# An attention and feed-forward block for 16 batches: half of each group's Ln and Sigmoid, squares and weighing move up half a step

### Which function is being tuned?

```python
Xn = (X - mu) / sqrt(var + 1e-5)
Q, K, V, G = split(Xn @ W_in.T + b_in)           # per head, 4 x 8 columns
sq = q2 + k2.T - 2 * Q @ K.T                     # 256 x 256 per batch and head
dist = sqrt(maximum(sq, 0))
W = (1e-4 + dist) ** (-2)
A = W / (1e-4 + sum(W)) @ V
a = X + (G * A) @ W_out.T + b_out
x = layernorm(X + a)
lhs_scale = max(abs(x), 1e-12) / 127             # per row; rhs_scale per column
x = layernorm(x + (int8(x / lhs_scale) @ int8(rhs / rhs_scale)) * lhs_scale * rhs_scale)
```

### What does the change do?

In step s ScalarE takes units 2 and 3 of group s-1 and units 0 and 1 of group s, where it took all four units of group s-1. GpSimd squares chunks 4 to 7 of group s-1 and 0 to 3 of group s. TensorE weighs batch 1 of group s-2 and batch 0 of group s-1; the first part of the output rows is that of group s-2, the second that of group s-3. The Sqrt of ScalarE for the rows (`deviations`) stands last in its step. Steps 0 and 1 have orders of their own, and step 1 has its first `split` ahead of the squares. Ln, Sigmoid and squares count through all 32 units and 64 chunks. VectorE squares chunks 55, 57, 59 and 61, ScalarE chunk 62, GpSimd the other 59; before, VectorE had four, ScalarE three and GpSimd 57. The drain has a new order on every engine and holds two units in place of four. The orders of the DMA queue and of steps 0 and 1 of TensorE and VectorE are left out of the diff here, and so are the drains of those two; the old lines of the step functions stand in the kernel above.

```diff
--- before.py
+++ after.py
...
-        LAST = {w_pool: (0, 2, 4), w_dve: (1, 3), w_act: (5, 6, 7)}
-
-        BY_VECTOR = {NG - 2: (3, 7)}
+        BY_VECTOR = (55, 57, 59, 61)
+        BY_SCALAR = (62,)
+        CHUNKS = 2 * UNITS
+        VECTOR_VG = (2, 3, 4, 5, 6, 7)
+
+        def squared_by(c):
+
+            before = sum(i <= c for i in BY_VECTOR), sum(i <= c for i in BY_SCALAR)
+            if c in BY_VECTOR:
+                return w_dve, before[0]
+            if c in BY_SCALAR:
+                return w_act, before[1]
+            return w_pool, c + 1 - sum(before)
 
...
+            def step(s):
+                p, g = (s + 1 < NG, (s + 1) * GB)
+                if s == 0:
+                    normalise_ahead(2)
+                    normalise_ahead(3)
+                    normalise_ahead(4)
                     split(g)
+                    normalise_ahead(5)
+                    normalise_ahead(6)
+                    square(8 * s)
+                    normalise_ahead(7)
                     split(g + 1)
+                    square(8 * s + 1)
+                    square(8 * s + 2)
+                    square(8 * s + 3)
+                elif s == 1:
+                    split(g)
+                    square(8 * s - 4)
+                    square(8 * s - 3)
+                    square(8 * s - 2)
+                    square(8 * s - 1)
+                    split(g + 1)
+                    square(8 * s)
+                    square(8 * s + 1)
+                    square(8 * s + 2)
+                    square(8 * s + 3)
+                else:
+                    if p:
+                        split(g)
+                    square(8 * s - 4)
+                    square(8 * s - 3)
+                    square(8 * s - 2)
+                    if p:
+                        split(g + 1)
+                    square(8 * s - 1)
+                    if s >= 3:
+                        negative_bias(s - 3, F_MAIN[s % 2])
+                    square(8 * s)
+                    square(8 * s + 1)
+                    square(8 * s + 2)
+                    square(8 * s + 3)
 
             split(1)
+            pool.wait_ge(rstd_ok, 2)
+            all_steps(step)
+            square(60)
+            square(63)
 
...
-            def square_last(c):
-                act.wait_ge(sig_ok, (NG - 1) * UNITS + c // 2 + 1)
-                a = wts[1][:, c * CHUNK:(c + 1) * CHUNK]
+            def square(c):
+                act.wait_ge(sig_ok, c // 2 + 1)
+                a = wts[c // CHUNKS % 2][:, c % CHUNKS * CHUNK:(c % CHUNKS + 1) * CHUNK]
                 nc.scalar.activation(a, a, ACT.Square).then_inc(w_act, 1)
 
-            def ln(t, w, n):
-                act.wait_ge(sq_ok, t * (GB * PAIRS) + 4 * (n + 1))
-                a = w[:, n * UNIT:(n + 1) * UNIT]
+            def ln(unit):
+                act.wait_ge(sq_ok, 4 * (unit + 1))
+                a = wts[unit // UNITS % 2][:, unit % UNITS * UNIT:(unit % UNITS + 1) * UNIT]
                 nc.scalar.activation(a, a, ACT.Ln, scale=LN_SCALE).then_inc(ln_ok, 1)
 
-            def sig(t, w, n):
-                act.wait_ge(ln_ok, t * UNITS + n + 1)
-                a = w[:, n * UNIT:(n + 1) * UNIT]
+            def sig(unit):
+                act.wait_ge(ln_ok, unit + 1)
+                a = wts[unit // UNITS % 2][:, unit % UNITS * UNIT:(unit % UNITS + 1) * UNIT]
                 nc.scalar.activation(a, a, ACT.Sigmoid, scale=-0.5, bias=SIG_BIAS).then_inc(sig_ok, 1)
 
...
+            def step(s):
+                p = s + 1 < NG
+                if s == 0:
                     evict_xT(act, by_scalar, s + 1, 0)
                     qk_evict(s + 1, 0)
+                    ln(4 * s)
+                    sig(4 * s)
                     evict_xT(act, by_scalar, s + 1, 1)
+                    ln(4 * s + 1)
                     qk_evict(s + 1, 1)
+                    sig(4 * s + 1)
+                elif s == 1:
+                    ln(4 * s - 2)
+                    evict_xT(act, by_scalar, s + 1, 0)
+                    ln(4 * s - 1)
+                    qk_evict(s + 1, 0)
+                    sig(4 * s - 2)
+                    sig(4 * s - 1)
+                    ln(4 * s)
+                    ln(4 * s + 1)
+                    evict_xT(act, by_scalar, s + 1, 1)
+                    sig(4 * s)
+                    qk_evict(s + 1, 1)
+                    sig(4 * s + 1)
+                else:
+                    ln(4 * s - 2)
+                    ln(4 * s - 1)
+                    if p:
+                        evict_xT(act, by_scalar, s + 1, 0)
+                    ln(4 * s)
+                    if s >= 4:
+                        normalise_out(s - 4, F_MAIN[s % 2], s - 3)
+                    if p:
+                        qk_evict(s + 1, 0)
+                    ln(4 * s + 1)
+                    sig(4 * s - 2)
+                    if p and 2 * s + 2 not in VECTOR_VG:
+                        evict_vg(act, by_scalar, s + 1, 0)
+                    if p:
+                        evict_xT(act, by_scalar, s + 1, 1)
+                    sig(4 * s - 1)
+                    if p:
+                        qk_evict(s + 1, 1)
+                    sig(4 * s)
+                    sig(4 * s + 1)
+                    if p and 2 * s + 3 not in VECTOR_VG:
+                        evict_vg(act, by_scalar, s + 1, 1)
+                    deviations(s - 2, F_MAIN[s % 2])
 
...
-            all_steps(act, fill, step)
-            ln(NG - 1, wts[(NG - 1) % 2], 0)
-            ln(NG - 1, wts[(NG - 1) % 2], 1)
-            ln(NG - 1, wts[(NG - 1) % 2], 2)
-            ln(NG - 1, wts[(NG - 1) % 2], 3)
-            deviations(NG - 3, F_MAIN[1])
-            sig(NG - 1, wts[(NG - 1) % 2], 0)
-            sig(NG - 1, wts[(NG - 1) % 2], 1)
+            all_steps(step)
+            ln(4 * NG - 2)
             normalise_out(NG - 4, F_MAIN[0], NG - 3)
-            sig(NG - 1, wts[(NG - 1) % 2], 2)
+            ln(4 * NG - 1)
+            sig(4 * NG - 2)
+            evict_sums(act, by_scalar, NG - 1, 0, A_LAST[0])
             evict_oT(act, by_scalar, NG - 2, F_MAIN[0])
-            square_last(5)
-            sig(NG - 1, wts[(NG - 1) % 2], 3)
-            evict_sums(act, by_scalar, NG - 1, 0, A_LAST[0])
+            sig(4 * NG - 1)
+            evict_oT(act, by_scalar, NG - 1, F_LAST[0])
             last_deviation(F_MAIN[1], 1, 1)
             last_deviation(F_MAIN[0], 0, 2)
-            square_last(6)
-            evict_oT(act, by_scalar, NG - 1, F_LAST[0])
-            square_last(7)
+            square(62)
+            evict_sums(act, by_scalar, NG - 1, 1, A_LAST[1])
             last_deviation(F_LAST[0], 0, 3)
-            evict_sums(act, by_scalar, NG - 1, 1, A_LAST[1])
             evict_oT(act, by_scalar, NG, F_LAST[1])
             last_deviation(F_LAST[1], 0, 4)
             last_deviation(F_MAIN[0], 1, 5)
+            last_deviation(F_LAST[0], 1, 6)
             normalise_out(NG - 2, F_MAIN[0], NG - 2)
-            last_deviation(F_LAST[0], 1, 6)
             last_deviation(F_LAST[1], 1, 7)
             normalise_out(NG - 1, F_LAST[0], NG - 1)
             normalise_out(NG, F_LAST[1], NG)
...
+            def step(s):
...
+                else:
+                    distances(s, 0, 0, 2)
+                    weigh(s - 2, 1, 0, 2, A_MAIN[1])
+                    distances(s, 0, 2, 4)
+                    if p:
+                        x_transpose(s + 1, 0)
+                    weigh(s - 2, 1, 2, 4, A_MAIN[1])
+                    distances(s, 0, 4, 6)
+                    if s >= 3:
+                        q_transpose(s - 3, part_2)
+                    if p:
+                        project_qk(s + 1, 0)
+                    distances(s, 0, 6, 8)
                     tokens_first(s - 2, 1, A_MAIN[1])
+                    if p:
+                        head_sums(s + 1, 0)
+                    if s >= 3:
+                        feed_forward(s - 3, part_2)
+                    distances(s, 1, 0, 2)
+                    if p:
+                        project_vg(s + 1, 0)
+                    o_transpose(s - 2, part_1)
+                    distances(s, 1, 2, 3)
+                    weigh(s - 1, 0, 0, 2, A_MAIN[0])
+                    if p:
+                        x_transpose(s + 1, 1)
+                    weigh(s - 1, 0, 2, 4, A_MAIN[0])
+                    if p:
+                        project_qk(s + 1, 1)
+                    distances(s, 1, 3, 5)
+                    tokens_first(s - 1, 0, A_MAIN[0])
+                    distances(s, 1, 5, 6)
+                    if p:
+                        head_sums(s + 1, 1)
+                    project_out(s - 2, part_1)
+                    distances(s, 1, 6, 8)
+                    if p:
+                        project_vg(s + 1, 1)
 
...
+            def step(s):
...
+                else:
+                    clamps(s, 0, 0, 1)
+                    if f:
+                        inverses(s - 3, part_2)
+                        dve.wait_ge(inv_ok, s - 2)
```

(196 more changed lines are left out.)

355 lines of the change are left out of this document (99 added, 256 removed).

### What does the profiler show before the change?

How to read it: one execution, slowest core, us unless ns; L and a number is a source line. 1 busy time by engine, 2 the same in 40 slices (tenths; PEclk the granted TensorE clock), 3 DMA queues, 4 the chain that set the end, 5 groups by cost and what they waited for, 6 DMA issues and landing times.

```text
span 431.2 us, 6012 instructions
## 1 busy us (share of the span) xinstructions
PE 322.8 (75%) x2216; PEld 170.1 (39%) x2216; DVE 311.5 (72%) x691; ACT 312.0 (72%) x230; POOL 310.3 (72%) x163
## 2 busy tenths in 40 slices
PE   1588699868799798689769985997797865826850
PEld 0233344323344464345345543543353523322530
DVE  6685466645386669968986899589759996296776
ACT  1324344958597769978997999899799997745603
POOL 5419774199979996999899979989996892083000
PEclk9999999999788699969966999799579776565975
DMA  7133565707566273608264626462644110000001
GB/s 223 34 124 115 155 199 187 164 5 185 143 138 173 46 202 79 169 19 202 52 176 119 150 74 166 116 151 85 156 131 112 49 53 0 26 24 0 27 0 49
DMA packets 35510, 46.13 MB, mean 107 GB/s; under 512 B 2719, under 2 KB 27555, under 8 KB 33104
## 3 DMA queue, kind: packets, MB, share of 16 engines
q1 hardware_dynamic: 34954, 45.50, 39.8%
q10 hardware_dynamic: 528, 0.26, 0.2%
HBM read 30.54 MB, written 15.20 MB: 106 GB/s over the span
## 4 chain that ended last, share of the span: by engine, by line
PE 36%; DVE 25%; ACT 16%; issue 10%; POOL 5%; DMA 4%; SPq 2%; ACTq 0%; DVEq 0%; POOLq 0%
PE av_ps L858 8%; DVE wts L1077 7%; ACT wts L649 7%; PE sq_ps L822 6%; PE pm L802 4%; PE pm L782 4%; DMA kop<-parts 3%; PE fm L887 3%; ACT wts L654 3%; DVE wts L1147 2%; PE av_ps L763 2%; POOL wts L508 2%; PE fm L888 2%; PE pm L792 1%; PE fm L763 1%
## 5 line engine op out<-in xcount | busy, mean ns | idle before, releaser
L508 POOL TENSOR_TENSOR wts<-wts 128x2048 f32<-128x2048 f32 x54 | 194.8, 3640 | 19.7 <-ACT wts L654 19.7
L1077 DVE TENSOR_SCALAR wts<-sq_ps 128x1024 f32<-128x1024 f32 x128 | 152.9, 1217 | 68.8 <-PE sq_ps L822 68.5
L649 ACT ACTIVATE wts<-wts 128x4096 f32<-128x4096 f32 x32 | 114.5, 3614 | 1.0 <-DVE wts L1077 1.0
L654 ACT ACTIVATE wts<-wts 128x4096 f32<-128x4096 f32 x32 | 114.7, 3612 | 0.1
L822 PE MATMUL sq_ps<-qop,kop 78*128 78x256 bf16 x512 | 93.2, 327 | 18.8 <-DVE wts L1077 12.5
L858 PE MATMUL av_ps<-wts,vg 128*9 128x256 f32 x960 | 74.7, 467 | 4.3 <-DVE o L1093 2.6
L822 PEld LDWEIGHTS sq_ps<-qop,kop 78*128 78x128 bf16 x512 | 50.9, 113 | 56.2 <-DVE wts L1077 23.6
L802 PE MATMUL pm<-w_vg,xnT 128*128 128x256 f32 x64 | 33.3, 616 | 20.5 <-DVE rest L1059 20.5
L858 PEld LDWEIGHTS av_ps<-wts,vg 128*9 128x9 f32 x960 | 27.3, 106 | 43.4 <-issue 28.1
L525 POOL CAST parts_sb<-rest 128x768 bf16<-128x768 f32 x30 | 24.7, 824 | 26.0 <-DVE rest L1059 25.0
L782 PE MATMUL pm<-xnT,w_qk 128*128 128x256 f32 x64 | 28.8, 541 | 3.7 <-ACT xnT L301 3.7
(11 more groups left out here) (167 smaller groups left out, 426.3 us busy)
## 6 DMA issues: line engine op xcount, KB each, us to landing
qop<-parts SPq DMA_DIRECT2D x15, 576.0 KB
kop<-parts SPq DMA_DIRECT2D x45, 192.0 KB
parts<-parts_sb SPq DMA_DIRECT2D x32, 192.0 KB, 2.3
vg<-vg_stage SPq DMA_DIRECT2D x16, 272.0 KB, 2.2
vg<-vg SPq DMA_DIRECT2D x8, 544.0 KB, 9.6
xres<-in_L_attn_X SPq DMA_DIRECT2D x8, 256.0 KB, 8.9
out<-z SPq DMA_DIRECT2D x7, 256.0 KB, 2.3
xin<-xn SPq DMA_DIRECT2D x12, 128.0 KB, 2.4
```

Of the source, the lines that this page charges most:

```text
L508: nc.gpsimd.tensor_tensor(a, a, a, ALU.mult).then_inc(w_pool, n)
L649: nc.scalar.activation(a, a, ACT.Ln, scale=LN_SCALE).then_inc(ln_ok, 1)
L654: nc.scalar.activation(a, a, ACT.Sigmoid, scale=-0.5, bias=SIG_BIAS).then_inc(sig_ok, 1)
L1077: nc.vector.tensor_scalar(wts[u][:, at:at + PAIR], sq_ps[p % 2][:, :], SQ_FLOOR, None, ALU.max).then_inc(sq_ok, 1)
```

### What were the times without the change?

| quantity | before |
|---|---|
| time, median of 3 runs | 433.32 us (431.82 to 433.33) |
| the profiled execution's own time | 433.13 us |
| its span | 431.2 us |
| TensorE clock granted, mean | 0.854 of full speed |
| TensorE matmul busy | 322.8 us (75%) |
| VectorE busy | 311.5 us (72%) |
| ScalarE busy | 312.0 us (72%) |
| GpSimd busy | 310.3 us (72%) |

### Faster or slower?

The edit saved 8.7% of the run time.

| quantity | before | after |
|---|---|---|
| time, median | 432.57 us (429.99 to 433.33, 4 runs) | 393.09 us (390.98 to 394.61, 4 runs) |
| span of the profiled execution | 431.2 us | 391.2 us |
| TensorE clock granted, mean | 0.854 | 0.891 |
| ScalarE busy | 312.0 us (72%) | 316.8 us (81%) |
| GpSimd busy | 310.3 us (72%) | 316.3 us (81%) |

The ratio is 0.913, 95% interval 0.909 to 0.917: faster by 8.7%, about 39 us. The forecast was 408 us with a range of 396 to 425.

What follows compares the result with a forecast made beforehand. The prediction held that no single engine sets the pace: four engines with about 310 us of work each take turns. Its terms summed as 433.3 - 14 - 7 - 8 + 4 = 408 us, 80% range 396 to 425.

Steps and rivals of the forecast that it cites:

- the drain: Stretch from the last Ln table load: 14.2 us of work and another 7 us of waits or other work come off.
- the fill: Step 1: split put first, squares fill GpSimd's idle time; 8 us of the 13.3 us gained.
- the two ends: Start and end of the kernel: the change acts only there, taking no work out of the steps of about 42.1 us.
- The tail behind the last ScalarE square: End of the kernel: the 23.8 us from the last ScalarE square to the end of the span stay.
- The price of ScalarE's closer coupling to VectorE's clamps: Six steps: ScalarE works on same-step clamps, VectorE meets its Sqrt after the next step's first clamp; 0.7 us each, 4 us.
- the rival of +6 us for each step: Six steps: closer coupling stalls each by 6 us, eating the 29 us and more; about 440 us, slower 0.10.

### Why the direction was right and the size wrong

The main cause of the 39 us is that half a step of work left the drain, the stretch from the last clamp to the end, and that step 2 begins earlier. The drain lost two units of Ln and Sigmoid with the squares, weighing and rows that follow them, and fell from 79.3 to 51.2 us, 28.1 of the 40.0 us of span. Step 2 began 10.6 us earlier, most of it because GpSimd's first split of step 1 (a part of what prepares the operands of step 2) no longer stands behind two squares that wait for a Sigmoid: with that alone changed in the kernel before, step 2 began 7.3 us earlier. The two units were taken up by steps 0 and 1, where ScalarE's idle time fell from 32.7 to 6.8 us, and the steps between did not get longer. When one and then both units were put back into the drain of the changed kernel, its drain took 59.9 and 69.4 us, 9.1 us for a unit. These runs also show that units and orders only work together: with the new order of TensorE kept and the units back, TensorE waited for GpSimd's squares in step after step (63.6 us in all with one unit back, 153.9 us with both), and the kernels took 460.9 and 587.6 us.

The sum was -21 us for the drain, -8 us for the fill and +4 us for the steps, 25 us in all. The spans gave -28.1, -10.6 and -1.3 us, 40.0 us in all. Each term erred to the same side, and 393.1 us lies below the range of 396 to 425 us. The step that failed is the drain: it was priced by ScalarE's work and a part of ScalarE's waits, while VectorE and TensorE set its length. Point by point:

- The gain must come from the two ends, as the pace of a step stays. Right: 38.7 of the 40.0 us came from there, and a step of ScalarE (from one Ln table load to the next, steps 6 to 7) took 42.1 us before and 42.2 us after.
- The drain, the largest error. The forecast took 14.2 us of work from ScalarE's stretch of 51.4 us (from the last table load for Ln to the end of the last Sigmoid) and 7 us of the other 23 us in it, and left all behind the last Sigmoid as it was. The stretch fell by 27.1 us, to 24.3 us. The longest waits of ScalarE in it were 4.5, 1.8 and 8.6 us, 14.8 us together, and only 4.3 us are left. From that table load to the end of the span it was 83.7 us and is 52.0 us, 31.7 us less where 21 us were forecast. The waits were for VectorE, GpSimd and TensorE, whose drain work had half a step less to do as well: VectorE's fell by 11.9 us and TensorE's matmuls' by 15.9 us. The chain of work that ended last shows the same. In the kernel before it has about 42 us of VectorE and 29 us of TensorE in the drain and no Ln or Sigmoid at all. Its longest pieces (start, us, what) are VectorE's squares (line 1147) and the weighing (line 858):

```profile
352.18 8.88 DVE wts L1147 x2
...
370.94 6.48 PE av_ps L858 x64
...
392.90 5.66 PE av_ps L858 x64
```

In the changed kernel about 24 us of VectorE and 19 us of TensorE are left in it, and the rows of the weighing (line 808) are those of one batch in place of two:

```profile
351.88 3.60 PE av_ps L808 x32
...
356.02 2.43 PE av_ps L808 x32
```

- The squares, a term that the forecast did not have. Behind the last Sigmoid ScalarE had two squares among other work, 8.6 us to the end of the last; now one, 4.4 us. With the old shares of the squares put back alone, the changed kernel took 398.9 us in place of 393.1 us and its drain 55.1 us in place of 51.2 us. In the kernel before VectorE also took 9.0 us for two squares that stood in the chain, as they ran beside squares of GpSimd; in the changed kernel two cost 4.5 us.
- The tail behind the last ScalarE square stays. Right: 23.8 us before, 23.3 us after.
- The fill, 8 us of the 13.3 us that GpSimd idled ahead of two squares in step 1, with the split behind them. The mechanism holds, the size was a little low: step 2 began 10.6 us earlier. The order of the split is most of it. Put ahead alone in the kernel before it brought step 2 forward by 7.3 us and the time by 5.5 us (431.8 to 426.3); put back alone in the changed kernel it cost 6.2 us at step 2, and about 4 us of time by a ratio whose interval overlaps that of the changed kernel.
- The price of ScalarE's closer coupling to VectorE's clamps, +4 us over six steps, and the rival of +6 us for each step. Neither came: from the first distances of step 2 to the last clamp 239.2 us became 237.9 us. ScalarE's waits for clamps rose from 1.0 to 8.4 us in all, so the coupling is there, but it did not lengthen the steps. Within them VectorE's waits for distances fell from 40.4 to 12.1 us, while its waits for weighed sums rose from 1.7 to 22.9 us; its idle time hardly changed (46.9 and 44.8 us). No run shows the 0.7 us for each step.

How the 28.1 us of the drain divide is only in part shown. By the runs with units put back, two units are 18.2 us, and the old shares are 3.9 us; the other 6.0 us were not isolated. This sum is rough. With the units back the drain's chain begins with ScalarE's Ln, which the kernel before does not have in it, here with both units back:

```profile
516.77 10.63 ACT wts L627 x3
```

In those runs ScalarE also loaded its last table for Ln 0.8 us before the last clamp ended, as in the changed kernel, but in the kernel before 4.4 us before it. Counted from that table load to the end, the 31.7 us are 18.1 us for two units, 3.9 us for the shares and 9.7 us that stay open. VectorE's squares beside GpSimd's took 4.4 us more before than after (8.97 and 4.54 us) and stood in the chain, so they are a candidate; the new order of the drain is another. The granted clock rose with the shorter time (0.854 to 0.891 as a mean, 0.67 to 0.70 in the drain), and TensorE's matmuls were busy for 23.6 us less; how much of the 40 us hangs on that was not tested.

That filling idle time alone is not the gain was shown on the kernel before: with the split ahead and two Sigmoids and four squares already in step 0 it took 422.4 us, its drain still 80.8 us, and step 2 began at 106.0 us, no earlier than with the split alone (426.3 us, step 2 at 105.4 us).

### What carries over to other kernels?

In a pipeline whose engines are all near full in the running steps, look at each engine's idle time at the start and at the stretch behind the last input: half a stage less of distance between two stages takes work out of the second and puts it into the first, here at no cost in between (239.2 and 237.9 us). Move every stage that hangs on it together, since an order that is half moved can be worse than none (460.9 us against 431.8 us here). To price such a stretch, follow the chain of work that ended last through it: here it ran through VectorE and TensorE, and the work that left them counted, not only that of the engine whose units were moved.

### What did the hardware show?

VectorE's square of 128x2048 fp32 took 2.26 to 2.28 us in the changed kernel. In the kernel before the same instruction took up to 5.69 us (duration min/median/max in ns in the second line):

```profile
L1147 DVE TENSOR_TENSOR wts<-wts x4: 2380/3724/5685, 352.1 to 391.6; 128x2048 f32<-128x2048 f32 x4
```

Two of them ran at 352.10 us, beside two squares of GpSimd:

```profile
352.10 8.97 DVE L1147 TENSOR_TENSOR wts<-wts 128x2048 f32<-128x2048 f32 x2
```

```profile
349.71 9.21 POOL L508 TENSOR_TENSOR wts<-wts 128x2048 f32<-128x2048 f32 x2
```

By themselves two such squares take 4.5 us on VectorE and 7.2 us on GpSimd, 11.7 us together. From 349.71 to 361.07 us are 11.4 us: they took turns. In the changed kernel GpSimd had its turn to wait, with a product of 128x4 that took 0.20 us elsewhere and 2.16 us beside VectorE's square at 342.28 us:

```profile
342.44 2.16 POOL L503 TENSOR_TENSOR small<-small 128x4 f32<-128x4 f32 x1 [5.31 <-DVE small L1075]
```

The Trainium skill, in "SBUF — State Buffer", section "Who interferes with whom", says that a VectorE instruction with two SBUF inputs contends with a GpSimd instruction that reads SBUF, and that the port pair they share is an exclusive lock. The traces agree: 11.4 us for both pairs of squares where the one after the other would take 11.7 us. By these rows, having both engines square at once gives little; the changed kernel has most of VectorE's squares beside idle time of GpSimd.

A change of ScalarE's tables cost 1.31 us. The changed kernel has 30 table loads in place of 24, all six more of them in its first two steps, for the alternation of Ln and Sigmoid. At 1.28 us each they are 7.7 us, two ScalarE squares less take off 3.8 us, and ScalarE's busy time rose by 4.8 us in all. One such change:

```profile
43.97 3.62 ACT L629 ACTIVATE wts<-wts 128x4096 f32<-128x4096 f32 x1
47.61 1.28 ACT L634 ACT_TABLE_LOAD   x1
48.90 3.62 ACT L634 ACTIVATE wts<-wts 128x4096 f32<-128x4096 f32 x1
```

From the end of Ln at 47.59 us to the start of Sigmoid at 48.90 us are 1.31 us. The Trainium skill, in "ScalarE: Activation LUTs", section "What ACT_TABLE_LOAD costs", puts a switch at about 1.28 us for the load and 1.38 us for a drain, 2.66 us in all. The load agrees with the trace, the drain does not show here, and the measurement decides.
